# Output projection as seven block products in the pipeline of the Q and U units, with y kept unnormalised

### Which function is being tuned?

```python
def attn(x):                                   # 16 heads of 128
    Q, K = relu(x @ wq.T) / s, relu(x @ wk.T) / s
    V, U = x @ wv.T, silu(x @ wu.T)
    O = srms_norm(Q @ (K^T V per head)) * U
    return O @ wo.T

x = layernorm(x + attn(x), eps=1e-5)           # called y here

def ffn(y):
    logits = l2norm(y) @ l2norm(sim, 0) - sigmoid(gates)
    w = masked softmax of relu(logits), with the two best as fallback
    q, k, v = (sum_e w[n, e] * (y @ proj[e]) for proj in (q_proj, k_proj, v_proj))
    ao = causal_attention(q, k, v)
    return sum_e (w[n, e] * ao) @ o_proj[e]

z = layernorm(y + ffn(y), eps=1e-5)
```

### Which lines change?

The wo weights are centred over their 2048 output columns and stored as bf16 during the K, V stage, through the path that o_proj already takes. The wo product becomes 64 further units of the Q, U pipeline (8 chunks of 8), in blocks of two outputs by 512 tokens, with results added straight into 10 buffers that hold x. x is centred per token: GpSimd sums x over the features during the K, V stage (128 blocks of 128 x 512), TensorE spreads the mean, GpSimd subtracts it. y is stored centred and not scaled; 1/sigma goes into the routing weights of the mixing, sigma into those of the output, and the epsilon of the second norm into a row that is added to its sum of squares. The six plain tiles go; mixing runs 96 units, and the statistics and routing of chunk 7 run inside its first eight. VectorE adds PSUM results (d1 to d6), GpSimd makes one half-block sum, centres two blocks and issues two stores a unit, ScalarE squares two blocks.

```diff
+            def sum_x(q):
+                c, j = (q // 16 + 1) % 8, q % 16
+                e.wait_ge(s_xsg[q % 2], 16 * (q // 2 + 1))
+                if q > 0:
+                    e.wait_ge(s_xsm, q)
+                if j == 0:
+                    if q > 0:
+                        e.wait_ge(s_xss, q)
+                    e.tensor_copy(xacc[:], xstg[:, q % 2, :]
+                                  ).then_inc(s_xsm, 1)
+                else:
+                    e.tensor_tensor(xacc[:], xacc[:], xstg[:, q % 2, :],
+                                    ALU.add).then_inc(s_xsm, 1)
...
+                for q in range(24 if gr == 2 else 72):
+                    sum_x((0 if gr == 2 else 24) + q)
...
+            for q in range(96, 128):
+                sum_x(q)
...
+        NR = NU + 64
+        MU = KU + NR
...
+        def po_c22(e, u):
+            e.wait_ge(s_sd, KN + u + 1)
+            e.wait_ge(s_sf, KN + u + 1)
+            e.tensor_tensor(blk(2 * u + 1)[:, 256:512], cq7[:],
+                            cq5[:, u % 2, :], ALU.add).then_inc(s_v2, 1)
...
+            def center(n):
+                c = n // 16
+                e.wait_ge(s_res[n % 4], 16 * (n // 4 + 1))
+                e.wait_ge(s_xmc, c + 1)
+                e.tensor_tensor(blk(n)[:], blk(n)[:],
+                                xm[:] if c > 0 else xacc[:],
+                                ALU.subtract).then_inc(s_xc, 1)
...
+            for u in range(-1, NWU):
+                if u == -1:
+                    e.wait_ge(s_p[4], KN - 1)
+                    load_slot(e, 5, 2)
+                if u + 1 < NWU:
+                    center(2 * u + 2)
+                    center(2 * u + 3)
+                if u == 0:
+                    e.wait_ge(s_p[4], KN)
+                    load_slot(e, 5, 3)
+                if u >= 1:
+                    po_c22(e, u - 1)
+                    po_store(e, 2 * u - 2)
+                if u >= 2:
+                    po_store(e, 2 * u - 3)
...
-            qu_product(e, 7, NU - 1)
-            e.wait_ge(s_wo, 112)
-            for c in range(8):
-                e.wait_ge(s_oul[c % 2], 16 * (c // 2) + 16)
-                for k in range(16):
-                    n = 16 * c + k
-                    if n >= 4:
-                        e.wait_ge(s_av, n - 3)
-                    elif n == 0:
-                        e.wait_ge(s_xm, KU + NU - 1)
-                    elif n == 2:
-                        e.wait_ge(s_ym, KU + NU)
-                    elif n == 3:
-                        e.wait_ge(s_vb, NU)
-                    if n == 14:
-                        e.wait_ge(s_wo, 128)
-                    for j in range(NCH):
-                        mm = e.matmul(
-                            pW[:, n % 4, :],
-                            wop[:, k // 2, j,
-                                k % 2 * 128:k % 2 * 128 + 128],
-                            ou[c % 2][:, j, :],
-                            start=(j == 0), stop=(j == NCH - 1))
-                        if n == 0 and j == 7:
-                            qu_product(e, 4, NU - 1)
-                        if n > 1 and j == 7:
-                            stats(n - 2)
...
-            stats(127)
-            plain_tile(e, 0, lambda: means(7))
-            ltrans(7)
-            plain_tile(e, 1)
-            wtrans(7)
...
+        def pe_wo(e):
...
+            for u in range(NWU):
+                r, c, i = NU + u, u // 8, u % 8
+                qu_product(e, 1, r)
+                qu_product(e, 5, r)
+                qu_product(e, 7, r - 1)
+                qu_product(e, 2, r)
+                if c > 0 and i == 3:
+                    ltrans(e, c - 1)
+                elif c < 7 and i == 5:
+                    x_mean(c + 1)
+                elif c > 0 and i == 7:
+                    wtrans(e, c - 1)
+                qu_product(e, 6, r)
+                if c > 0 and i == 2:
+                    means(e, c - 1)
+                qu_product(e, 3, r)
+                if u >= 2:
+                    stats(e, u - 2)
+                qu_product(e, 4, r - 1)
...
+        def ve_d5(e, u):
+            n = 2 * u + 1
+            e.wait_ge(s_p[4], KN + u + 1)
+            e.wait_ge(s_xc, n + 1)
+            e.tensor_tensor(blk(n)[:, 0:256], pQX[(NU + u) % 3][:, 0:256],
+                            blk(n)[:, 0:256], ALU.add).then_inc(s_xm, 1)
...
+            def d1(u):
+                n = 2 * u
+                e.wait_ge(s_p[1], KN + u + 1)
+                e.wait_ge(s_xc, n + 1)
+                e.wait_ge(s_zm, KN + u)
+                e.tensor_tensor(cq1[:], pQX[(NU + u) % 3][:, 0:256],
+                                blk(n)[:, 0:256], ALU.add
+                                ).then_inc(s_sa, 1)
...
+            for u in range(NWU):
...
+                if u >= 2:
+                    ve_d5(e, u - 2)
+                d1(u)
+                if u == 0:
+                    c22(NU - 1)
+                else:
+                    ve_d6(e, u - 1)
+                d2(u)
...
+                    if i == 2:
+                        sums_copy(e, c - 1)
+                    elif i == 4:
+                        route(e, c - 1)
+                        eps_rows(e, c - 1)
+                    elif i == 5:
+                        route1(e, c - 1)
+                    elif i == 6:
+                        route2(e, c - 1)
+                d3_(u)
...
+            e.tensor_tensor(wrt[:, 4 * p:4 * p + 4, :], d3(2), tkb(2),
+                            ALU.mult).then_inc(s_vu, 1)
+            e.tensor_tensor(d3(4), d3(2), tkb(0),
+                            ALU.mult).then_inc(s_vu, 1)
...
-            for t in range(2, 2 * NPL):
-                plain_tile(e, t)
             for w in range(NW + 1):
-                x = w + NPL
+                x = w
...
                     if w == 0:
-                        e.wait_ge(s_mm1, 16)
-                        e.wait_ge(s_s2, 8)
-                    if w >= 2:
-                        e.wait_ge(s_xm, MU + w - 1)
+                        wait_w(e, 0)
+                        e.wait_ge(s_zm, MU)
+                    else:
+                        e.wait_ge(s_xm, MU + w - 1 - (w == 1))
                     product(w, 1, ps, pXX[w % 2], y_quarter(x, 0, 0),
                             w_quarter(ps, 0, 0), True)
...
-                    if c > 0:
-                        e.wait_ge(s_ss, 2 * c)
-                    e.tensor_copy(psum_q[:], asq[:, n % 3, :]
-                                  ).then_inc(s_qa, 1)
+                    e.wait_ge(s_xsl, 112 + 16 * (c + 1))
+                    e.tensor_tensor(psum_q[:], psum_q[:], asq[:, n % 3, :],
+                                    ALU.add).then_inc(s_qa, 1)
```

More of the change, by code:

```diff
@@ new lines, in build_program @@
+        rb_off += [osb_off + 2048 * i for i in range(4)]
+        rb_off += [uf_off, uf_off + 2048]
+        rb = [at(f"rb_{i}", [128, 512], off=rb_off[i]) for i in range(10)]
+        xm = at("xm", [128, 512], off=osq_off)
+        asq1 = at("asq1", [128, 4, 512], BF16, off=uf_off + 4096)
+        assert top[0] == inv_off
+        xsl = at("xsl", [128, 512], off=inv_off)
+        s2c = at("s2c", [128, 256], off=inv_off)
+        r128 = at("r128", [128, 256], off=inv_off + 2048)
+        vb1 = at("vb1", [128, 512], off=oust_off)
@@ L438, in build_program @@
         s_qo = sem("q_of_odd_head")
+        s_xsg = [sem(f"x_block_for_mean_staged{i}") for i in range(2)]
+        s_xsm = sem("x_block_summed")
+        s_xss = sem("x_sums_stored")
+        s_wsp = sem("wo_slot4_weight_sums")
         KU = 60
@@ L574, in load_xb @@
                     e.wait_ge(s_xst[i], 64)
-            e.dma_start(xb[:, n % 2, :, :], xbf_s[chunk_of[n]]
+            elif c >= 0:
+                for i in range(2):
+                    e.wait_ge(s_ost[i], 16 * (25 + c))
+            e.dma_start(xb[:, n % 2, :, :],
+                        oub_s[c] if c >= 0 else xbf_s[chunk_of[n]]
                         ).then_inc(s_xl[n % 2], 16)
@@ L1163, in silu @@
                              AF.Silu).then_inc(s_uev, 1)
-            for r in range(NU + 2):
+            for r in range(NU):
                 v, i = r // 4, r % 4
@@ L1299, in gate @@
                                 ).then_inc(s_vo, 1)
-            e.wait_ge(s_opw, 16 * E)
+            e.wait_ge(s_opw, 16 * NOC)
+            e.wait_ge(s_xsm, 128)
             x_sum(e, 0, 1)
             x_sum(e, 0, 2)
-            for r in range(NU + 3):
+            for r in range(NU):
                 v, i = r // 4, r % 4
@@ new lines, in stats @@
+        def stats(e, u):
+            c, i = u // 8, u % 8
+            e.wait_ge(s_sq, 2 * u + 2)
+            if u == 0:
+                e.wait_ge(s_iv, 128)
+                e.wait_ge(s_vb, 127)
+            elif i == 0:
+                e.wait_ge(s_rc, c)
+                e.wait_ge(s_s2, c)
+            for g in range(4):
+                n, h = 2 * u + g % 2, 256 * (g // 2)
+                mm = e.matmul(
```

(82 more changed lines are left out.)

1340 lines of the change are left out of this document (694 added, 646 removed).

### What did one profiled run look like?

One profiled execution on the slowest core, in us unless ns is written; L12 is line 12 of the kernel. 1 busy time (PEld: TensorE's weight loads), 2 busy tenths in 40 slices (PEclk: granted clock), 3 DMA queues, 4 the chain that ended last, 5 costly groups with the idle time before them and its releaser, 6 DMA issues.

```text
span 4126.9 us, 70732 instructions; the slowest of 8 cores (4108.0 to 4126.9 us)
## 1 busy us (share of the span) xinstructions
PE 4002.5 (97%) x22688; PEld 2157.2 (52%) x22688; DVE 2681.7 (65%) x3519; ACT 1977.5 (48%) x3635; POOL 872.9 (21%) x643
## 2 busy tenths in 40 slices
PE   5999999999999999999998899999999998999998
PEld 2444444468888888744444344444444443444443
DVE  3344555547777776546565698969887896466554
ACT  1222222247776766622221377777777774222332
POOL 1000202210100000000002233334333331333442
PEclk8999999999999999999999899999999998999999
DMA  9455754253544435576586535353535342333324
GB/s 214 90 138 143 151 171 104 91 117 115 126 119 121 124 113 135 133 206 203 175 228 155 144 88 127 83 132 82 133 92 121 89 133 87 95 103 107 101 90 140
DMA packets 405367, 528.21 MB, mean 128 GB/s; under 512 B 17139, under 2 KB 290932, under 8 KB 394948
## 3 DMA queue, kind: packets, MB, share of 16 engines
q1 hardware_dynamic: 297796, 399.43, 30.4%
q0 software_dynamic: 100432, 94.91, 15.9%
q10 hardware_dynamic: 6784, 29.36, 2.0%
HBM read 475.28 MB, written 126.48 MB: 146 GB/s over the span
## 4 chain that ended last, share of the span: by engine, by line
PE 93%; DMA 4%; DVE 1%; issue 1%; SPq 1%; POOL 0%; ACT 0%; DVEq 0%; ACTq 0%; POOLq 0%
PE pW L1659 11%; PE pO L2521 11%; PE pXa L2004 8%; PE pXb L2004 7%; PE pQY L1033 5%; PE pFa L639 5%; PE pFb L639 5%; PE pYa L2004 4%; PE pQXa L1033 4%; PE pQXb L1033 4%; PE pQXc L1033 4%; PE pYb L2004 4%; PE pZ L2004 4%; PE pQZ L1033 3%; PE pGa L639 2%; PE pGb L639 2%
## 5 line engine op out<-in xcount | busy, mean ns | idle before, releaser
L2521 PE MATMUL pO<-waoT,opr 128*128 128x512 bf16 x2048 | 511.5, 379 | 0.0
L2081 ACT ACTIVATE wst<-pXa,wrt 128x128 bf16<-128x128 f32 x564 | 372.6, 1033 | 178.6 <-PE pXa L2004 178.6
L1659 PE MATMUL pW<-ou,wop 128*128 128x512 bf16 x2048 | 451.2, 379 | 0.0
L2081 ACT ACTIVATE wst<-pXb,wrt 128x128 bf16<-128x128 f32 x552 | 365.5, 1034 | 141.5 <-PE pXb L2004 141.5
L1474 POOL TENSOR_TENSOR ysum<-ybf 128x1024 bf16<-128x1024 bf16 x93 | 202.5, 2178 | 675.2 <-PE pXa L2004 345.7
L1659 PEld LDWEIGHTS pW<-ou,wop 128*128 128x128 bf16 x2048 | 197.3, 98 | 259.3 <-issue 30.0
L2521 PEld LDWEIGHTS pO<-waoT,opr 128*128 128x128 bf16 x2048 | 198.2, 98 | 233.5 <-issue 7.5
L1687 ACT ACTIVATE asq<-abuf 128x512 bf16<-128x512 f32 x128 | 80.5, 629 | 374.3 <-DVE abuf L1761 371.4
L1469 POOL TENSOR_TENSOR ysum<-ybf 128x1024 bf16<-128x1024 bf16 x93 | 215.5, 2317 | 59.1 <-DMA ybf<-ybf_s 59.1
L2658 ACT ACTIVATE asq<-a 128x512 bf16<-128x512 f32 x104 | 65.5, 630 | 320.6 <-DVE a L2588 320.6
L2134 DVE TENSOR_REDUCE accf<-wst 128x128 f32<-128x2048 bf16 x96 | 193.9, 2020 | 27.1 <-DVE wst L2128 27.1
(11 more groups left out here) (330 smaller groups left out, 8528.7 us busy)
## 6 DMA issues: line engine op xcount, KB each, us to landing
ybf<-ybf_s SPq DMA_DIRECT2D x96, 1024.0 KB, 6.4
xb<-xbf_s SPq DMA_DIRECT2D x46, 2048.0 KB, 8.1
xs<-x_fm SPq DMA_DIRECT2D x128, 256.0 KB, 5.6
ys<-y_s SPq DMA_DIRECT2D x128, 256.0 KB, 2.8
y_s<-abuf SPq DMA_DIRECT2D x56, 512.0 KB, 8.6
z_fm<-a SPq DMA_DIRECT2D x52, 512.0 KB, 3.1
xbf_s<-xb SPq DMA_DIRECT2D x8, 2048.0 KB, 7.6
opst<-oprojh ACTq DMA_DIRECT2D x16, 1024.0 KB, 7.5
```

Source lines behind the costliest of these rows:

```text
L1659: mm = e.matmul(pW[:, n % 4, :], wop[:, k // 2, j, k % 2 * 128:k % 2 * 128 + 128], ou[c % 2][:, j, :], start=(j == 0), stop=(j == NCH - 1))
L2081: op = e.activation(dst[:, :, s0 + i], by_expert(src[:])[:, :, i], AF.Copy, scale=wrt[:, g, c + i:c + i + 1])
L2521: mm = e.matmul(pO2[:, n % 2, :], opr(ei)[:, k * 128:(k + 1) * 128], waoT(c)[:, ei, :], start=(ei == 0), stop=(ei == E - 1))
```

### How fast was the old version?

| what | before |
|---|---|
| time, median of 3 (range) | 4126.76 us (4116.99 to 4127.16) |
| profiled execution, span of the slowest core | 4126.9 us |
| its TensorE busy | 4002.5 us, 97% |
| its VectorE, ScalarE, GpSimd busy | 2681.7, 1977.5, 872.9 us |
| 0 to 960 us (K, V): TensorE, VectorE, GpSimd busy; mean of the DMA engines | 901.93, 465.31, 113.78 us; 0.57 |
| 960 to 1727 us (Q, U) | 766.72, 552.20, 31.75 us; 0.45 |
| 1727 to 2240 us (wo) | 511.78, 281.99, 34.53 us; 0.71 |
| 2240 to 2330 us (plain tiles, first units) | 64.65, 60.34, 37.79 us; 0.75 |
| 2330 to 2800 us (mixing) | 469.05, 385.73, 179.15 us; 0.42 |
| granted clock, 2240 to 2330 us, against the wo stage | 0.84, 1.00 |

### Faster or slower?

The edit cost 4.3% of the run time.

The kernel with the change takes 4299.7 us (two executions, 4299.65 and 4299.67; the other two, at 4706 and 4896 us, had the cores of one or both dies at a lower clock and are left out). Before, it takes 4124.7 us. The ratio is 1.0428, 95% interval 1.0407 to 1.0448: 175 us slower, where some 74 us faster was predicted.

The account below looks back on a forecast made before the run. TensorE was taken to bound the kernel where the change acts (busy 511.78 of 513 us in the wo stage). The terms summed as 4127 - 58 - 33 + 17 = 4053 us, range 4028 to 4105 us.

Parts of the forecast that it names:

- the 17 us that had been set aside: Allowance against the gain, about 17 us: spreading the mean, last-chunk statistics in mixing, routing steps delaying VectorE's adds, K, V traffic.
- GpSimd has room: Q, U-style wo units: two centrings, half a block and two issues make 4.6 us, against 6.8 us of TensorE a unit.
- 58 us saved in the wo stage, from one product fewer in eight: Wo stage: plain product's 2048 matmuls take 451.2 us, 64 new units 393 us, so 58 us saved.
- 33 us from plain tiles and gaps ahead of the mixing: End of wo to last pZ: 1207.5 us becomes 1174, 33 us saved from routing-chain and y-load gaps and six plain tiles.
- The rival that was named: VectorE and GpSimd waits stretch wo units from 6.8 to 8.5 us: stage grows 109 us, about 4162 us; chance slower 0.08.

### Why was the prediction wrong?

The main cause of the loss is GpSimd's summing of x in the K, V stage: 128 blocks, loaded and added one by one on the queue that also loads and sums the weights of the first Q, U units. With 120 of the 128 loads and additions left out the kernel took 4186.6 us instead of 4299.7: 113 of the 175 us. The second cause is GpSimd's centring of x in the wo stage. With it cut to 8 of 512 columns, and nothing else changed, the stage was 44 us shorter (525.9 against 570.2 us) and the kernel took 4271.8 us; on top of leaving out the sums and the centring of the wo weights, the same cut took the time from 4178.5 to 4119.3 us, 59 us less. With all three gone the kernel was as fast as before the change, which took 4119.2 us beside it.

By stages, the miss of 247 us (4299.7 against 4053 us forecast) is 151 us in the K, V and Q, U stages, 104 us in the wo stage (45.6 us longer, where 58 us shorter was forecast) and 9 us in the mixing, less the 17 us that had been set aside.

- **"GpSimd has room", 4.6 us of work a unit against 6.8 us of TensorE.** This was to show that GpSimd can take the new work, and this step failed. It priced GpSimd in the wo stage only, by its own busy time, and did not price its queue in the K, V stage at all; more traffic in that stage was part of a lump of 17 us. The busy time itself was nearly right: GpSimd was busy 320.2 us over the 64 units, 5.0 us a unit. The sums of x were in the diff with their places in the queue: 96 of them ahead of or between weight loads that other stages wait for, and 32 ahead of the slot sums. Their durations were on the page too (1.22 us for such an addition, 0.78 us for an issue). What no row gave was the wait for each load: 4.8 us a sum in the batch of 72, where the additions alone are 1.3. With the additions kept and 120 loads left out, Q, U began 83 us earlier on average over the four cores that had no stretch at a low clock. TensorE stood for 92.2 us at the first Q, U unit, and had lost some 47 us before it. Not all of these 47 us are the sums': leaving out the centring of the wo weights as well brought Q, U forward by another 26 us on average.
- **The additions and VectorE.** The prediction had no term for what one of these two engines does to the other. With the additions of x kept and their loads left out, VectorE's sums of x quarters took 1115 ns on average, and 802 ns without the additions. In the K, V stage that cost little: Q, U began 9 us later, by the two cores (6 and 7) that can be compared at the same granted clock. That kernel took 4235.1 us, but its slowest core had lost time at a granted clock of 0.79 before the first addition. In the wo stage it cost more, with GpSimd's queue: the 44 us above. The Trainium skill states the contention on the page "SBUF — State Buffer", in the section "Who interferes with whom": a VectorE instruction with two SBUF inputs contends with a GpSimd instruction that reads SBUF, for a pair of ports that only one of them can hold at a time. The traces agree for instructions of that kind: a routing step with two inputs had a median of 674 ns with the full centring and 225 ns with the centring cut to 8 columns.
- **58 us saved in the wo stage, from one product fewer in eight.** Here the term was mis-sized: the work did shrink, but not the stage. A unit without a wait takes 6.87 us from first product to first product (2184.39 to 2191.26 us), close to the 6.8 that was forecast. But a unit took 8.73 us on average ((2439.0 - 1880.2)/64), and the stage grew by 45.6 us. While one product runs, other engines must add up the results of those before it, and these engines have other work in order ahead of the sums that TensorE waits for: with a chunk's routing cut from 26 VectorE instructions to 4, and nothing else changed, the stage was 26 us shorter. Even with the small centring, and without the sums of x and the centring of the wo weights, the stage took 524.1 us, as long as the plain one (524.6): TensorE had 33 us less work and stood idle for 35 us. Of these, 28 us are three waits for a centred block of x, two of them while its load was late (23.04 us for the longest, with the DMA engines busy all the time). The term, forecast at 58 us, was worth about nothing even then.
- **33 us from plain tiles and gaps ahead of the mixing.** The mechanism held and most of the size: the stretch from the end of wo to the last product of the mixing went from 1207.5 to 1183.2 us, 24 us shorter.
- **The rival that was named**, other engines setting the pace of the new units at 8.5 us, came true for the wo stage at 8.73 us a unit. Its 4162 us did not: the 151 us of the K, V and Q, U stages were in neither sum. A slower kernel had been given a chance of 0.08. The 17 us set against the gain were an allowance without rows.
- **The clock.** The wo stretch ran at a mean granted clock of 0.95, after 1.00 before. A granted clock of 1.00 is the level of 2.4 GHz. Right after a wait of 14.55 us a product of eight matmuls took 1.87 us instead of 1.04, and the granted clock was 0.50 (2411.0 to 2413.0 us), the level of 1.2 GHz. So an idle microsecond cost more than itself, which the prediction had left out; an estimate from the mean of 0.95 over 570.2 us is up to 28 us of TensorE's time at full clock, some of which it was idle.

What stays open: why leaving out the centring of the wo weights brought Q, U forward by 26 us on average and the time down by only 8; what makes the K, V stage 13 us longer than before when sums and centring of weights are both gone; how the gain of the small centring divides between VectorE's faster steps and GpSimd's shorter queue; and how much of the last waits goes with the loads of the mixing weights.

### What carries over to other kernels?

When a change gives work to an engine that looks idle, follow that engine's queue through every stage, in program order: what stands behind the new work, when must it be ready, and how long is one step with its waits, not with its busy time. A product saved on the bounding engine is only worth its columns while everything that feeds it keeps up, each chunk's extra steps and the loads at the stage's end included. Price an instruction by what it takes beside its new neighbour: here a median of 674 ns in place of 225 for a step of VectorE beside GpSimd's centring. When an experiment's time is to be split into causes, compare the same core at the same granted clock. Work that prepares an algebraic shortcut (sums, centring, spreading) belongs in the sum at full price, before the shortcut's gain.

### What did the runs show of the hardware?

- A GpSimd chain of load, add, load with two buffers ran at 3.4 us a step on average over the last 32 sums (904.7 to 1013.6 us), for a 1.3 us addition: 0.56 us pass between its end and the next dependent issue, 0.55 us go to the issue, and the rest is the load. Behind 16 weight loads on the same queue a load of 256 KB landed 49.3 us after its issue, where the median of such loads is 4.1 us.
- A VectorE instruction of 128 x 64 elements with two inputs, 0.22 us at its shortest, had a median of 0.67 us and took up to 1.16 us (L2005) in the stage with GpSimd's 1.25 us subtractions, and one of 128 x 4 with one input took 2.90 us once (L1986, median 0.24 us) while two of them ran; with the subtractions cut to 8 columns the longest cases of both were 0.24 us.
- Two neighbouring cores at a time could have a granted clock of about 0.8 for over 100 us (0.79 from 50 to 200 us, when another core had 0.98), though all eight run the same program; the core began the next stage 25 us later than that other one (954.4 against 929.1 us).
- The cores of one run entered the Q, U stage at different times once GpSimd's chain set it: 998.2 to 1024.3 us over the eight cores, where it had been 866.3 to 884.5 us before.
